# Neighbour search of a sparse graph: column codes written to PSUM by TensorE from a transposed adjacency, in place of a GpSimd multiply and TensorE transposes

## The chip, the core and the metric

The kernel runs on one core of one Trainium2 chip. The time is the device time of one execution in microseconds (us), from the start of the program to the end of its last engine. The engines are PE (TensorE, matmuls; PEld is its weight load), DVE (VectorE), ACT (ScalarE), POOL (GpSimd) and SP (SyncE, which here only issues DMAs). Each runs its own list of instructions in order and waits on semaphores. Matmul results land in PSUM, eight banks of 512 f32 numbers per partition; PE, ACT and DVE can reach it.

## The reference, cut to what matters

Four layers of a graph network run over 3327 nodes of 256 features. `adj` holds about 8 neighbours per node besides the node itself. Three of the four layers are attention over the neighbours of each node:

```python
x, adj            # (3327, 256) f32; (3327, 3327) int32, 0.24% of ones, and a diagonal of ones
qkv = layer_norm(x, g1, be1) @ w_qkv
scores = einsum('nhd,mhd->hnm', q, k) * SCALE
scores = where(adj != 0, scores, -inf)
x = x + einsum('hnm,mhd->nhd', softmax(scores), v).reshape(n, 256) @ w_proj + b_proj
x = x + gelu(layer_norm(x, g2, be2) @ w1 + b1) @ w2 + b2
```

The second layer is a mean over the neighbours, weighted by one score per node, which the kernel computes with the transposed adjacency as a matrix of zeros and ones.

## The kernel before

Nodes are padded to 3328, which is T = 26 tiles of 128. The program is a sequence of blocks; in each, the five engines run one function. The first block (`first_sync`, `first_pe`, `first_act`, `first_dve`, `first_pool`) turns the adjacency into a list of up to 24 neighbours per node, stores the transposed adjacency in one-byte numbers for the second layer, computes the first layer's q, k and v, and sorts the nodes by the length of their lists. The blocks after it gather the neighbours' rows by these lists, and do the rest of the four layers. The change touches the first block alone; the second layer's block differs in the start value of one semaphore count.

For each tile t of 128 nodes the first block does this.

- SP loads 128 rows of `adj` (`adj_rows`, int32, 3328 columns, two buffers; L404). The next load into a buffer waits until ACT has read it (`rows_bf`).
- ACT turns the rows into bf16 zeros and ones (`adj_rows_bf`, two buffers; `adjacency_rows`, L476).
- POOL multiplies each of the 13 segments of 256 columns by the numbers 1 to 256 (`found`, which lies in the space of `w_and_w`; L680). It waits until DVE has searched the tile two before (`searched`).
- DVE takes the 8 largest numbers of each segment (MAX8, L511), adds the segment's base (L517, L522, through two `edge_candidates` buffers), takes out the node's own number (L526), takes the 24 largest of the 104 candidates in three rounds of MAX8 and MATCH_REPLACE8 (L533, L538), and counts them (L543, L547).
- PE transposes the 26 squares of the bf16 rows into PSUM (L448), ACT copies them out as one-byte numbers (L495, the tile `adj_transposed_tile` or, for odd tiles, `x_plus_bias`), and SP stores them (L418). PE counts each node's edges with 26 matmuls of one column (L458), and ACT keeps the counts (L487). They are compared with the counts of the lists at the end: if a list does not hold all edges, a flag sends the program through a dense path.

Between these stand the stages of the first layer's q, k and v, for pairs of tiles: DVE takes the statistics (L229 to L237, in the gaps between the MAX8s) and normalises (L254, L255), POOL computes the reciprocal deviation (L263, L265), PE turns the pair (`qkv_turn`, L281) and multiplies it by `w_qkv` (L305: per tile two matmuls with 512 columns and two with 256, in f32, which the profile shows as two records each), ACT copies the results out (L286 to L330) and SP stores them (L339, L340). A plan gives for each step of the loop over t which of these stages stand in it: for an odd step `v1` of the last pair, then `qkv_turn` and `qk0`, for an even one `v0` and `qk1`. The node features are loaded by ACT's queue (L468), two pairs at the start and eleven in step 1.

After the last tile, `sort_by_degree` (L553 to L599) computes each node's place by list length on DVE, POOL scatters the lists to their places with 26 indirect DMAs (L686), they are loaded again, and `lists_by_place` makes row numbers of them. Every later block waits for that.

## Time and profile before

| what | value |
|---|---|
| time, median of 3 runs | 2154.69 us (2149.68 to 2160.43) |
| profiled execution: its time, its span | 2155.97 us, 2154.2 us |
| busy over the span | PE 70%, DVE 72%, ACT 32%, POOL 54% |
| first search (MAX8) on DVE | 17.64 us |
| last tile's list done, sort begins (L553) | 367.62 us |
| places known (L599), first scatter on POOL | 382.31 us, 382.80 us |
| first gather of the next block | 429.59 us |
| TensorE's granted clock, 100 to 300 us | 0.67 of full |
| DMA engines, 100 to 300 us | busy 0.52, 187 GB/s |

The first block takes about 425 of the 2154 us. Busy shares over the span say little about it, since the later blocks have other limits; so all that follows is read from windows and timelines of the first 385 us. A clock of 0.50 in a window is TensorE at 1.2 GHz, 1.00 is 2.4 GHz, and what lies between is a mean of both levels. The DMA share is the mean of 16 engines.

### The profile page before, as it was taken

How to read it: one execution, taken by the hardware profiler on the slowest of the kernel's cores; microseconds unless marked ns; L12 is line 12 of the kernel's file. 1: busy time of each engine (PE TensorE's matmuls, PEld its weight loads, DVE VectorE, ACT ScalarE, POOL GpSimd, SP SyncE). 2: the span in 40 equal slices, each digit the busy share in tenths (PEclk: the TensorE clock that was granted, in tenths of full speed). 3: DMA queues.
4: the chain of work that ended last, by engine and by line, in shares of the span. 5: the costliest groups of instructions: out<-in, count | busy, mean ns of one | idle time of the engine just before them, and what ended most of it. 6: DMA issues, size and time to landing. Idle time of an engine off the chain costs nothing. (4 is left out here: it accounts for less than half of the span.)

```text
span 2154.2 us, 23350 instructions
## 1 busy us (share of the span) xinstructions
PE 1498.6 (70%) x7150; PEld 1106.1 (51%) x7150; DVE 1548.9 (72%) x3743; ACT 686.1 (32%) x1211; POOL 1173.1 (54%) x1196
## 2 busy tenths in 40 slices
PE   3665555117987888739981788888887178878886
PEld 2433333005765666637750566666665046656665
DVE  6999999148778887326644878888751388889881
ACT  5655553002432333212330243244332023223321
POOL 7544552475777666003437566767621737667640
PEclk9766666557888999969995799899999579989988
DMA  9555541184666555044438566756621736576530
GB/s 332 202 195 198 198 166 56 33 289 130 192 182 192 178 173 169 9 133 137 169 126 282 150 191 198 208 186 207 202 67 73 265 124 190 171 196 186 179 112 10
DMA packets 126566, 358.56 MB, mean 166 GB/s; under 512 B 29076, under 2 KB 46744, under 8 KB 123096
## 3 DMA queue, kind: packets, MB, share of 16 engines
q0 software_dynamic: 68336, 223.81, 34.3%
q1 hardware_dynamic: 52872, 129.48, 17.0%
q10 hardware_dynamic: 5216, 3.58, 0.6%
q8 instruction: 64, 1.05, 0.2%
q14 instruction: 78, 0.64, 0.1%
HBM read 293.40 MB, written 63.39 MB: 166 GB/s over the span
## 5 line engine op out<-in xcount | busy, mean ns | idle before, releaser
L1330 POOL DMA_INDIRECT gathered_edges<-node_rows,neighbour_rows x693 | 701.0, 1012 | 214.3 <-issue 199.2
L1050 PE MATMUL ps_a<-gathered_edges,identity_f 128*128 128x256 f32 x882 | 323.3, 482 | 364.2 <-DVE gathered_edges L1216 268.5
L1050 PEld LDWEIGHTS ps_a<-gathered_edges,identity_f 128*128 128x128 f32 x882 | 178.5, 229 | 461.8 <-DVE gathered_edges L1216 285.4
L1084 PE MATMUL ps_w<-ff_input_transposed,w_and_w 128*128 128x256 f32 x1248 | 308.2, 404 | 8.1 <-ACT ff_input_transposed L287 8.1
L1096 PE MATMUL ps_o<-w_and_w,ff_hidden 128*128 128x256 f32 x1248 | 292.9, 387 | 0.0
L305 PE MATMUL ps_o<-w_qkv,qkv_input_transposed 128*128 128x512 f32 (+1 forms) x624 | 274.9, 585 | 21.5 <-issue 20.2
L1084 PEld LDWEIGHTS ps_w<-ff_input_transposed,w_and_w 128*128 128x128 f32 x1248 | 255.5, 207 | 50.2 <-ACT ff_input_transposed L287 10.9
L1178 DVE TENSOR_TENSOR query_times_key<-gathered_edges 128x512 f32<-128x512 f32 (+1 forms) x441 | 270.1, 616 | 15.2 <-DMA gathered_edges<-node_rows,neighbour_rows 7.2
L1184 DVE TENSOR_REDUCE edge_scores<-query_times_key 128x16 f32<-128x512 f32 (+1 forms) x441 | 268.3, 610 | 2.5
L1216 DVE TENSOR_TENSOR gathered_edges<-gathered_edges,ps_q 128x512 f32<-128x512 f32 (+1 forms) x441 | 267.5, 607 | 2.9 <-ACT ps_q L1126 2.0
L1096 PEld LDWEIGHTS ps_o<-w_and_w,ff_hidden 128*128 128x128 f32 x1248 | 237.3, 193 | 40.4 <-issue 9.0
L680 POOL TENSOR_TENSOR w_and_w<-adj_rows_bf,column_in_segment 128x3328 bf16<-128x3328 bf16 x26 | 168.6, 6487 | 108.7 <-DVE edge_candidates L511 97.1
L263 POOL TENSOR_SCALAR reciprocal_deviation<-mean_and_variance 128x2 f32<-128x2 f32 x91 | 25.7, 283 | 346.7 <-DVE mean_and_variance L237 346.1
L305 PEld LDWEIGHTS ps_o<-w_qkv,qkv_input_transposed 128*128 128x128 f32 x624 | 134.9, 229 | 106.4 <-issue 96.4
L1147 ACT ACTIVATE ff_hidden<-ps_w,bias_and_norm_columns 128x256 f32<-128x256 f32 x312 | 127.8, 471 | 154.0 <-PE ps_w L1084 153.5
L1126 ACT ACTIVATE ps_q<-exponents 128x72 f32<-128x72 f32 (+4 forms) x78 | 18.7, 240 | 490.9 <-DVE exponents L1205 490.7
L1225 DVE TENSOR_TENSOR gathered_edges<-gathered_edges 128x256 f32<-128x256 f32 x330 | 139.6, 423 | 9.3
L522 DVE TENSOR_TENSOR edge_candidates<-edge_candidates 128x104 f32<-128x104 f32 x26 | 136.2, 5239 | 0.9
L448 PE MATMUL ps_w<-identity_bf,adj_rows_bf 128*128 128x128 bf16 x676 | 63.2, 255 | 95.7 <-ACT x_plus_bias L495 48.9
L511 DVE MAX8 edge_candidates<-w_and_w 128x8 f32<-128x256 bf16 x338 | 115.7, 409 | 17.6 <-POOL w_and_w L680 17.6
L281 PE MATMUL ps_t<-identity_f,normalised 128*128 128x128 f32 x312 | 65.1, 347 | 62.0 <-DVE normalised L255 61.5
L448 PEld LDWEIGHTS ps_w<-identity_bf,adj_rows_bf 128*128 128x128 bf16 x676 | 48.2, 114 | 104.9 <-ACT x_plus_bias L495 53.0
(171 smaller groups left out, 1933.0 us busy)
## 6 DMA issues: line engine op xcount, KB each, us to landing
adj_rows<-adj_in SPq DMA_DIRECT2D x26, 1664.0 KB, 7.4
node_rows<-kvq_to_store SPq DMA_DIRECT2D x52, 384.0 KB, 2.5
gathered_edges<-node_rows,neighbour_rows POOLq DMA_INDIRECT x693, 3.8
adj_transposed_in<-adj_transposed SPq DMA_DIRECT2D x26, 416.0 KB, 3.2
own_rows_by_place<-kvq_to_store SPq DMA_DIRECT2D x26, 384.0 KB, 3.1
gathered_edges<-own_rows_by_place SPq DMA_DIRECT2D x26, 384.0 KB, 4.4
node_rows<-x_nodes SPq DMA_DIRECT2D x52, 128.0 KB, 2.6
w_and_w<-L_w SPq DMA_DIRECT2D x6, 1024.0 KB, 13.4
```

Source lines behind the costliest of these rows:

```text
L305: m = pe.matmul(ps_o[:, c0 // 512, 0:c1 - c0], h1T[:, k, i * P:(i + 1) * P], w_qkv[:, k, c0:c1], start=(k == 0), stop=(k == KD - 1))
L522: dve.tensor_tensor(cand[:, 0, :], cand[:, 0, :], cand[:, 1, :], ALU.add).then_inc(vec.sem, vec.one())
L680: pool.tensor_tensor(found[b].rearrange("p (s c) -> p s c", c=SEGMENT), adj_b_2[b].rearrange("p (s c) -> p s c", c=SEGMENT), iota_s[:].uns ...
L1050: pe.matmul(ps_a[:, 0:D], identf[:], ring[:, k % RING, 0, D:2 * D], start=(j == 0), stop=(j == duos[t] - 1)).then_inc(S["spread"], 1)
L1084: m = pe.matmul(ps_w[:, c % 2, j * 2 * P:(j + 1) * 2 * P], w_1[:, k, f * P:(f + 1) * P], h2T[:, k, :], start=(k == 0), stop=(k == KD - 1))
L1096: m = pe.matmul(ps_o[:, 1, i * D:(i + 1) * D], ffh[:, f, i * P:(i + 1) * P], w_2[:, f, :], start=False, stop=(i == 1 and f == KF - 1))
L1147: a = act.activation(ffh[:, f, :], src, ACT.Gelu_apprx_tanh, bias=cols[:, cb1 + f:cb1 + f + 1])
L1178: dve.tensor_tensor(prod[:, k % 2, 0:n, :], ring[:, k % RING, 0:n, 0:D], q, ALU.mult).then_inc(S["product"], 1)
L1184: dve.tensor_reduce(score[:, t % 2, first_slot(j) * HEADS:(first_slot(j) + n) * HEADS], prod[:, k % 2, 0:n, :].rearrange("p i (h c) -> p ( ...
L1216: last = dve.tensor_tensor(v, v, w.unsqueeze(3).to_broadcast([P, n, HEADS, HD]), ALU.mult)
L1225: last = dve.tensor_tensor(of[:, 0, :], of[:, 0, :], of[:, 1, :], ALU.add)
L1330: pool.indirect_dma_start(ring[:, k % RING, i, :], None, halves_d[table], bass.IndirectOffsetOnAxis(ap=nbr_row[:, t, c:c + 1], axis=0)).th ...
```

## The change

The host hands over the adjacency a second time, transposed and laid out tile by tile (`adj_by_target_tile`): row p of tile t holds, for each of the 26 squares m, the edges from source node 128m + p to the 128 target nodes of tile t. `adj_in` is now read for its diagonal alone.

- SP loads one such tile (`adj_by_target`, three buffers; as many bytes as before). ACT turns it into one-byte zeros and ones (`at_st`, `adj_transposed_tile`, three buffers; `edges`), and SP stores just that. The transposes, ACT's copies out of PSUM, the counting matmuls and the kept counts are gone.
- PE multiplies each square (as weights, one byte) by a diagonal matrix of 128 column codes (`codes`, bf16). The result in PSUM is, for each target node, the code of every source column where there is an edge, and zero elsewhere. Four squares fill one bank (a fill); seven fills make a tile, of which the last holds two squares. Four banks take turns, the two of `ps_q` and the two of `ps_w`. In the square on the diagonal a second matmul subtracts one, which makes the node's own number negative.
- The codes are bit patterns, rising with the column number: 0x2001 + column, read as bf16. DVE takes the 8 largest of each 256 columns from PSUM (two MAX8 per fill), so the candidates are global numbers, and neither a base nor the node's own number has to be dealt with. The 24 largest are taken by a chain (`best_of`) whose steps stand between the MAX8s of the next tile. Counting moves into one pair of instructions over all tiles ahead of the sort.
- A full list or a segment with eight edges now raises the flag of the dense path, in place of the compared counts.
- PE's q, k and v stages stand between the fills, one after every second fill, in place of between the transposes and the counts.
- POOL keeps the constants, the reciprocal deviations and the scatters. DVE makes the diagonal matrices at the start (28 instructions of 128 columns).

```diff
-            adj_i = sbuf("adj_rows", [P, 2, NP], I32, ph)
-            found = [w_ff[:, c:c + NP // 2].bitcast(BF16) for c in (0, KD * FF)]
+            adj_i = sbuf("adj_by_target", [P, 3, NP], I32, ph)
+            at_st = sbuf("adj_transposed_tile", [P, 3, NP], F8, ph)
+            codes = sbuf("column_codes_on_diagonals", [P, NP], BF16, ph)
+            fill_banks = [ps_q[:, 0, :], ps_q[:, 1, :], ps_w[:, 0, :], ps_w[:, 1, :]]
...
                 def load_adjacency(t):
-                    if t >= 2:
-                        sync.wait_ge(S["rows_bf"], t - 1)
-                    sync.dma_start(adj_i[:, t % 2, :], adj_d[t * P:(t + 1) * P, :]).then_inc(S[f"adj_landed_{t % 2}"], 16)
+                    if t >= 3:
+                        sync.wait_ge(S["edges_f8"], t - 2)
+                    sync.dma_start(adj_i[:, t % 3, :], by_target_d[t]).then_inc(S[f"adj_landed_{t % 3}"], 16)
...
-                        sync.wait_ge(S["at_evicted"], NG * (t + 1))
-                        sync.dma_start(adjT_d[t], at_st_2[t % 2]).then_inc(S[f"adjT_moved_{t % 2}"], 16)
+                        sync.wait_ge(S["edges_f8"], t + 1)
+                        sync.dma_start(adjT_d[t], at_st[:, t % 3, :]).then_inc(S[f"adjT_moved_{t % 3}"], 16)
...
+                        for n, m0 in enumerate(FILLS):
+                            bank = fill_banks[(NF * t + n) % 4]
+                            if NF * t + n >= 4:
+                                pe.wait_ge(S["searched"], NF * t + n - 3)
+                            for m in range(m0, min(m0 + 4, T)):
+                                block = at_st[:, t % 3, m * P:(m + 1) * P]
+                                c = pe.matmul(bank[:, (m - m0) * P:(m - m0 + 1) * P], block, codes[:, m * P:(m + 1) * P],
+                                              start=True, stop=(m != t))
+                                if m == t:
+                                    c = pe.matmul(bank[:, (m - m0) * P:(m - m0 + 1) * P], identb[:], minus[:], start=False, stop=True)
+                            c.then_inc(S["numbered"], 1)
+                            if n % 2 == 1 and rest:
+                                qkv_pe(pe, "first", 0, *rest.pop(0))
...
+                def edges(t):
+                    act.wait_ge(S[f"adj_landed_{t % 3}"], 16 * (t // 3 + 1))
+                    if t >= 3:
+                        act.wait_ge(S["numbered"], NF * (t - 2))
+                        act.wait_ge(S[f"adjT_moved_{t % 3}"], 16 * (t // 3))
+                    act.activation(at_st[:, t % 3, :], adj_i[:, t % 3, :], ACT.Sign, saturate=False).then_inc(S["edges_f8"], 1)
...
                 def neighbours(t):
+                    for n in range(NF):
+                        f = NF * t + n
+                        dve.wait_ge(S["numbered"], f + 1)
+                        k = 2 * n
+                        for half in range(2 if k + 1 < SEGS else 1):
+                            d = dve.max(cand[:, t, 8 * (k + half):8 * (k + half) + 8],
+                                        fill_banks[f % 4][:, half * SEGMENT:(half + 1) * SEGMENT])
+                            if half == 1 or k + 1 >= SEGS:
+                                d.then_inc(S["searched"], 1)
+                            bg.advance()
...
                 def sort_by_degree():
+                    dve.tensor_scalar(is_edge[:], rec[:, :, 2:], 0.0, None, ALU.is_gt).then_inc(vec.sem, vec.one())
...
+                    dve.tensor_reduce(found_n[:], is_edge[:], AX_X, ALU.add).then_inc(vec.sem, vec.one())
...
                 for t in range(T):
-                    pool.wait_ge(S["rows_bf"], t + 1)
-                    if t >= 2:
-                        pool.wait_ge(S["searched"], t - 1)
-                    pool.tensor_tensor(found[b].rearrange("p (s c) -> p s c", c=SEGMENT), adj_b_2[b].rearrange("p (s c) -> p s c", c=SEGMENT),
-                                       iota_s[:].unsqueeze(1).to_broadcast([P, SEGS, SEGMENT]), ALU.mult).then_inc(S["numbered"], 1)
                     if t % 2 == 1:
                         reciprocal_deviation(pool, 1)
```

How the instructions stand on the engines, at the two places that matter. On DVE before, the list of one tile (L517 to L547) is a chain behind the tile's thirteen MAX8s (L511), and each link waits for the one ahead of it:

```order
L511 MAX edge_candidates<-w_and_w 128x8 x13
L517 SCALAR_TENSOR_TENSOR edge_candidates<-edge_candidates,segment_base 128x104
L522 TENSOR_TENSOR edge_candidates<-edge_candidates 128x104
L526 MATCH_REPLACE edge_candidates<-own_number,edge_candidates 128x104
L533 MAX node_and_neighbours<-edge_candidates 128x8
L538 MATCH_REPLACE edge_candidates<-node_and_neighbours,edge_candidates 128x104
L533 MAX node_and_neighbours<-edge_candidates 128x8
L538 MATCH_REPLACE edge_candidates<-node_and_neighbours,edge_candidates 128x104
L533 MAX node_and_neighbours<-edge_candidates 128x8
L543 TENSOR_SCALAR is_edge<-node_and_neighbours 128x24
L547 TENSOR_REDUCE edges_found<-is_edge 128x1
```

On DVE now, the last five links alone are left (L512, L517 of the new file), each behind a MAX8 of the next tile (L500), which reads PSUM:

```order
L512 MAX node_and_neighbours<-edge_candidates 128x8
L500 MAX edge_candidates<-ps_q 128x8
L517 MATCH_REPLACE candidates_left<-node_and_neighbours,edge_candidates 128x104
L500 MAX edge_candidates<-ps_w 128x8
L512 MAX node_and_neighbours<-candidates_left 128x8
L500 MAX edge_candidates<-ps_w 128x8
L517 MATCH_REPLACE candidates_left<-node_and_neighbours,candidates_left 128x104
L500 MAX edge_candidates<-ps_w 128x8
L512 MAX node_and_neighbours<-candidates_left 128x8
```

The links of the chain are the same; the adding of the base, the taking out of the own number and the counting are gone from it.

On PE before, in an odd step, the q, k and v stages stand in one run between the tile's last transposes (L448) and its counts (L458):

```order
L448 MATMUL ps_w<-identity_bf,adj_rows_bf_2 128x128
L305 MATMUL ps_o<-w_qkv,qkv_input_transposed 128x256 [waits o1_free,t_free,w_qkv]
L305 MATMUL ps_o<-w_qkv,qkv_input_transposed 128x256
L281 MATMUL ps_t<-identity_f,normalised 128x128 [waits t_free,xn]
L281 MATMUL ps_t<-identity_f,normalised 128x128 x3
L305 MATMUL ps_o<-w_qkv,qkv_input_transposed 128x512 [waits o0_free,t_free,w_qkv]
L305 MATMUL ps_o<-w_qkv,qkv_input_transposed 128x512
L458 MATMUL ps_q<-all_ones,x_plus_bias 128x1 [waits counts_kept,at_evicted]
```

On PE now, they stand between fills (L451), and every fill waits for DVE (`searched`):

```order
L305 MATMUL ps_o<-w_qkv,qkv_input_transposed 128x256
L451 MATMUL ps_q<-column_codes_on_diagonals,adj_transposed_tile 128x128 [waits searched]
L451 MATMUL ps_q<-column_codes_on_diagonals,adj_transposed_tile 128x128 x3
L451 MATMUL ps_w<-column_codes_on_diagonals,adj_transposed_tile 128x128 [waits searched]
L451 MATMUL ps_w<-column_codes_on_diagonals,adj_transposed_tile 128x128 x3
L281 MATMUL ps_t<-identity_f,normalised 128x128 [waits t_free,xn]
L281 MATMUL ps_t<-identity_f,normalised 128x128 x3
L451 MATMUL ps_w<-column_codes_on_diagonals,adj_transposed_tile 128x128 [waits searched]
L451 MATMUL ps_w<-column_codes_on_diagonals,adj_transposed_tile 128x128 x3
L451 MATMUL ps_q<-column_codes_on_diagonals,adj_transposed_tile 128x128 [waits searched]
L451 MATMUL ps_q<-column_codes_on_diagonals,adj_transposed_tile 128x128 x3
L305 MATMUL ps_o<-w_qkv,qkv_input_transposed 128x512 [waits o0_free,t_free,w_qkv]
```

So PE can be four fills ahead of DVE, and a stage of q, k and v that waits for ACT (`t_free`, `o0_free`) holds up the fills behind it.

## Rows read from the trace of the kernel before

**Rows 1.** Windows: us, busy us (instructions) by engine, granted clock, DMA share, GB/s.

```profile
164.00:172.00 8.00, 7.54 (x60) 5.06 (x60) 7.73 (x25) 4.51 (x8) 1.29 (x1) 0.66 0.90 332
...
100.00:300.00 200.00, 116.74 (x871) 72.98 (x870) 195.19 (x413) 105.48 (x140) 97.33 (x28) 0.67 0.52 187
...
4.00:10.00 6.00, 0.00 (x0) 0.00 (x0) 0.00 (x0) 2.11 (x1) 4.24 (x82) 1.00 1.01 425
...
1800.00:2050.00 250.00, 205.63 (x833) 160.46 (x832) 216.63 (x509) 79.54 (x133) 172.89 (x177) 0.90 0.62 185
```

**Rows 2.** Groups of instructions, 0 to 382 us: busy us, mean ns, idle before.

```profile
L680 POOL TENSOR_TENSOR w_and_w<-adj_rows_bf,column_in_segment 128x3328 bf16<-128x3328 bf16 x26 | 168.6, 6487 | 108.7 <-DVE edge_candidates L511 97.1 <-ACT adj_rows_bf L476 11.6
...
L522 DVE TENSOR_TENSOR edge_candidates<-edge_candidates 128x104 f32<-128x104 f32 x26 | 136.2, 5239 | 0.9
...
L511 DVE MAX8 edge_candidates<-w_and_w 128x8 f32<-128x256 bf16 x338 | 115.7, 409 | 17.6 <-POOL w_and_w L680 17.6
```

**Rows 3.** Timeline, 158 to 188 us: start us, duration us, instruction, idle before.

```profile
158.80 6.50 POOL L680 TENSOR_TENSOR w_and_w<-adj_rows_bf,column_in_segment 128x3328 bf16<-128x3328 bf16 x1 [2.29 <-DVE edge_candidates L511]
158.99 6.43 DVE L522 TENSOR_TENSOR edge_candidates<-edge_candidates 128x104 f32<-128x104 f32 x1
...
172.24 6.49 POOL L680 TENSOR_TENSOR w_and_w<-adj_rows_bf,column_in_segment 128x3328 bf16<-128x3328 bf16 x1 [6.95 <-DVE edge_candidates L511]
...
187.10 6.50 POOL L680 TENSOR_TENSOR w_and_w<-adj_rows_bf,column_in_segment 128x3328 bf16<-128x3328 bf16 x1 [2.29 <-DVE edge_candidates L511]
```

**Rows 4.** Timeline of DVE, 150 to 159 us.

```profile
150.95 0.27 DVE L533 MAX8 node_and_neighbours<-edge_candidates 128x8 f32<-128x104 f32 x1
...
152.59 0.18 DVE L543 TENSOR_SCALAR is_edge<-node_and_neighbours 128x24 f32<-128x24 f32 x1
...
152.89 0.40 DVE L254 TENSOR_SCALAR normalised<-x_nodes,mean_and_variance,reciprocal_deviation 128x256 f32<-128x256 f32 x1
...
153.54 0.42 DVE L511 MAX8 edge_candidates<-w_and_w 128x8 f32<-128x256 bf16 x1
...
155.32 3.33 DVE L511 MAX8 edge_candidates<-w_and_w 128x8 f32<-128x256 bf16 x10
```

**Rows 5.** Groups of DVE, 430 to 2154 us: one input in PSUM, none.

```profile
L1247 DVE TENSOR_TENSOR attention_pair<-ps_a,denominators 128x256 f32<-128x256 f32 x78 | 32.5, 417 | 28.5 <-PE ps_a L1050 28.5
...
L1225 DVE TENSOR_TENSOR gathered_edges<-gathered_edges 128x256 f32<-128x256 f32 x330 | 139.6, 423 | 9.3
```

**Rows 6.** Timeline of PE, at four places.

```profile
10.92 1.89 PE L448 MATMUL ps_w<-identity_bf,adj_rows_bf 128*128 128x128 bf16 x16 [10.92 <-ACT adj_rows_bf L476]
...
165.26 4.89 PE L305 MATMUL ps_o<-w_qkv,qkv_input_transposed 128*128 128x256 f32 x8
...
170.64 1.05 PE L448 MATMUL ps_w<-identity_bf,adj_rows_bf 128*128 128x128 bf16 x16
...
358.10 2.83 PE L305 MATMUL ps_o<-w_qkv,qkv_input_transposed 128*128 128x256 f32 x8
```

**Rows 7.** DMA issues, whole span: count, KB each, us from issue to landing.

```profile
adj_rows<-adj_in SPq DMA_DIRECT2D x26, 1664.0 KB, 7.4
node_rows<-kvq_to_store SPq DMA_DIRECT2D x52, 384.0 KB, 2.5
...
node_rows<-x_nodes SPq DMA_DIRECT2D x52, 128.0 KB, 2.6
...
adj_transposed<-adj_transposed_tile SPq DMA_DIRECT2D x13, 416.0 KB, 5.5
```

**Rows 8.** Timeline of ACT and its queue, start of the program.

```profile
7.89 2.98 ACT L476 ACTIVATE adj_rows_bf<-adj_rows 128x3328 bf16<-128x3328 int32 x1 [4.79 <-DMA adj_rows<-adj_in]
...
19.58 14.19 ACTq L468 DMA_DIRECT2D x_nodes<-x_in  x11
```

**Rows 9.** Timeline, the sort and the first scatter.

```profile
367.62 0.18 DVE L553 CAST node_and_neighbours<-diagonal 128x26 f32<-128x26 int32 x1
...
382.80 1.24 POOL L686 DMA_INDIRECT eighbour_lists_by_degree<-node_and_neighbours,place_of_node_int  x1 [28.20 <-DVE place_of_node_int L599]
```

More of the change, by code:

```diff
@@ L393, in graph_layers @@
             place_i = sbuf("place_of_node_int", [P, T], I32, ph)
-            GROUPS = list(range(0, T, 8))
-            NG = len(GROUPS)
-            N_CONST = 16 + sum(c < NB for c in slots)
+            FILLS = list(range(0, T, 4))
+            NF = len(FILLS)
+            N_CODES = 4
+            N_CONST = 13 + sum(c < NB for c in slots)
+            fill_banks = [ps_q[:, 0, :], ps_q[:, 1, :], ps_w[:, 0, :], ps_w[:, 1, :]]
             plan = schedule("first", [(2 * g + o, stage, g) for g in range(PAIRS) for o, stage in
@@ L450, in first_pe @@
-                    for stage, g in plan.get(t, []):
-                        if stage not in ("qkv_norm", "qkv_normalise"):
-                            qkv_pe(pe, "first", 0, stage, g)
-                    if t < T:
-                        pe.wait_ge(S["at_evicted"], NG * (t + 1))
-                        if t > 0:
-                            pe.wait_ge(S["counts_kept"], t)
-                        for m in range(T):
-                            c = pe.matmul(ps_q[:, 1, 0:1], at_st_2[b][:, m * P:(m + 1) * P], ones[:, 0:1], start=(m == 0), stop=(m == T - 1))
-                        c.then_inc(S["counted"], 1)
+                        pe.wait_ge(S["edges_f8"], t + 1)
@@ L460, in first_pe @@
+                    for stage, g in rest:
+                        qkv_pe(pe, "first", 0, stage, g)
                     if t == T:
@@ L530, in neighbours, with best_of @@
+                def best_of(t):
+                    nbr = rec[:, t, 2:]
+                    dve.wait_ge(S["searched"], NF * (t + 1))
                     for r in range(NB // 8):
-                        a, b = (1, 2) if r % 2 == 0 else (2, 1)
-                        dve.wait_ge(vec.sem, m)
-                        dve.max(nbr[:, 8 * r:8 * r + 8], cand[:, a, :]).then_inc(vec.sem, vec.one())
+                        of = cand[:, t, :] if r == 0 else left[:, (r - 1) % 2, :]
+                        dve.max(nbr[:, 8 * r:8 * r + 8], of).then_inc(vec.sem, vec.one())
@@ L622, in lists_by_place @@
                     dense_test_dve(dve, over[:].rearrange("p t c -> p (t c)"))
+                dve.wait_ge(S["constants"], N_CODES)
+                dve.tensor_scalar(code_f[:], code_i[:], 16, None, ALU.logical_shift_left).then_inc(vec.sem, vec.one())
+                dve.wait_ge(vec.sem, vec.n)
+                for m in range(T):
+                    dve.tensor_scalar(codes[:, m * P:(m + 1) * P], identf[:], code_f[:].bitcast(F32)[:, m:m + 1], None,
+                                      ALU.mult).then_inc(S["codes"], 1)
+                dve.tensor_copy(identb[:], identf[:]).then_inc(S["codes"], 1)
+                dve.tensor_scalar(minus[:], identf[:], -1.0, None, ALU.mult).then_inc(S["codes"], 1)
                 dve.wait_ge(S["constants"], N_CONST)
@@ L1400, in gat_layer @@
                 LATE = ("mean0", "turn_mean")
-                moved_before = [T // 2, T // 2, 0]
+                moved_before = [len(range(b, T, 3)) for b in range(3)]
                 def adj_landed(engine, t):
```

135 lines of the change are left out of this document (40 added, 95 removed).

## The prediction, made before the changed kernel ran

> **What bounds the kernel now.** I read three views, the widest first. The windows show the first block in its steady stretch: between 100 and 300 us DVE is busy 195 of 200 us, PE 117, ACT 105, POOL 97, and the DMA engines 0.52 of the time [rows 1]. So DVE looks like the bound of this block. The groups then show what this busy time is: the costliest group of DVE is not the search (L511, 338 MAX8s of 409 ns) but L522, an addition of 104 numbers with a mean of 5239 ns [rows 2]. A MAX8 over as many numbers takes 0.27 us [rows 4], so some 5 us of each L522 are no work. The timeline shows what they are: L522 starts 0.19 us behind POOL's multiply and ends with it, 6.43 against 6.50 us [rows 3]. DVE stands still while POOL multiplies. And POOL starts only when DVE has searched the tile two before (idle 6.95 and 2.29 us, released by L511 [rows 3]), just where DVE comes to L522. The two take turns: two tiles take 187.10 - 158.80 = 28.3 us, 14.15 us per tile, 26 tiles up to the sort at 367.6 us [rows 3, 9].
>
> The Trainium skill, GPSIMD Engine Reference (Specifications), says that GpSimd's SBUF interfaces are shared with VectorE and that it contends with DVE instructions that have two SBUF inputs. The overlap above is this case, and shows that here it is a full stop.
>
> **The change, part by part.** POOL's multiply goes, and with it 6.43 - 0.27 = 6.15 us of waiting per tile on DVE. That alone would leave 8.0 us per tile. What is left on DVE, per tile:
> - Thirteen MAX8s. Ten in a row take 3.33 us [rows 4], so one costs 0.333 us, and thirteen 4.33. They now read f32 from PSUM in place of bf16 from SBUF. The nearest rows: a TENSOR_TENSOR of 128x256 with an input in PSUM takes 417 ns, one without 423 [rows 5]. I add nothing.
> - The chain of three MAX8s and two MATCH_REPLACEs. From the first to the instruction behind it takes 152.59 - 150.95 = 1.64 us when each waits for the last [rows 4]. Between other MAX8s the waits are covered; I take 1.2 us, with 1.1 and 1.64 as bounds.
> - Normalise, 153.54 - 152.89 = 0.65 us per pair, and the statistics, (155.32 - 153.54) less three MAX8s = 0.78 us per pair [rows 4]: 0.72 us per tile, unchanged.
>
> The sum is 6.25 us, between 6.1 and 6.7. The base, the own number and the counting cost nothing any more.
>
> On that first item the Trainium skill speaks against the change: VectorE: DVE Perf Modes (The TRN2 errata) gives 120 cycles plus the elements for a PSUM source and 58 plus the elements for an SBUF source, 62 cycles or 65 ns more per instruction. By that, thirteen MAX8s are 0.84 us dearer and the DVE's tile is an estimated 7.1 us. Rows 5 show no such difference, so I keep 6.25 in the sum; if the rule held, the case in which DVE sets a pace of 6.4 us would be out.
>
> PE loses the 26 transposes and the 26 counting matmuls per tile and gets 27 matmuls of 128 bf16 columns. Sixteen transposes of the same width take 1.89 us at the slow pace and 1.05 at the fast one [rows 6]: 27 take 3.2 or 1.8 us. The q, k and v stages stay: one tile's share of L305 is eight records, 4.89 us slow or 2.83 us fast, and half a turn, by its columns a twelfth of that, 0.4 or 0.2 us. PE's tile is 8.5 us slow and 4.8 us fast. The granted clock is a mean of 0.67 now [rows 1], with PE waiting 83 of 200 us. If PE had to run at 8.5 us per tile it would never be idle; in a later stretch where it is busy 206 of 250 us its clock is 0.90 [rows 1]. So I take a clock of about 0.85, between the two, and 4.8 / 0.85 = 5.7 us per tile.
>
> ACT has the Sign activation, 2.98 us [rows 8], and the unchanged evictions of q, k, v and of the turn; the four copies from PSUM of each tile go. That is under 5 us per tile.
>
> DMA moves the same bytes in less time. Per tile 1664 + 416 + 384 + 128 = 2592 KB, 2.65 MB [rows 7]. The rate with the engines full: 187 / 0.52 = 360 GB/s, 332 / 0.90 = 369, and 425 for loads alone [rows 1]. I take 370, since a third of the bytes are stores: 7.2 us per tile, with 6.2 and 7.4 as bounds. **This is more than any engine needs, so the transfers set the pace.** That they can stay full: SP issues the load of tile t + 3 when ACT has read tile t, so two loads (about 14 us of transfers with the stores between) are queued while ACT converts a third. ACT's wait for `adjT_moved` and `kv_stored` costs nothing by itself, as these stores lie in the same queue just behind a load that it needs anyway.
>
> The other rule that bears on this is in DMA: Bandwidth & Descriptors (Where 436 GB/s comes from): about 358 GB/s per core from HBM when both cores of a pair stream. The loads alone ran at 425, above it [rows 1]. At 358 the transfers of the block would take an estimated 6 us more than in my sum.
>
> The sum: 26 x 2.65 = 69.0 MB, the node features 3328 x 1 KB = 3.4 MB, w_qkv (256 x 768 x 4 bytes) 0.8 MB: 73.2 MB / 370 = 198 us. Behind the last load stand only stores, four of 416 KB and about six of 512 KB, 4.9 MB or 13 us, so the last tile lands at about 186 us. Then Sign 3.0, the last tile on DVE 6.4, the chain without cover 1.6: 197 us. Three engines and the queue are then all busy 0.7 to 1.0 of the time, in order and waiting for each other; for that I add 9 us (5%, chosen, between nothing and the case of PE below). DVE's list of the last tile is done at **206 us, where it is 367.6 now** [rows 9].
>
> At the start, DVE makes the codes, 28 instructions of 128 columns. At the 0.33 us of a 256-column normalise each [rows 4] that is at most 9.2 us from about 2.8 us on, while the first tile is converted at 10.9 us [rows 8]: hidden, or late by 1 us. ACT's queue is held for 14.2 us by the eleven loads of features [rows 8]. It now converts tiles 0 to 2 ahead of them; DVE needs 3 x 6.4 us from 11.5 us for these and would wait from about 31 to 37 us. The transfers run on meanwhile, so this costs nothing as long as they set the pace, and about 6 us where DVE does.
>
> Behind the tiles: the sort gets two instructions over all tiles, 1.4 us (the sort takes 15.2 us with some twenty [rows 9], a mean of 0.7). From the first scatter on, everything is as before, and PE's last q, k, v stages keep their place ahead of the end of the scatters. POOL's wait before the scatter (28.2 us, [rows 9]) is for the sort and moves with it.
>
> Gain: 367.6 - 206 - 1.4 = 160 us. The profiled execution took 2155.97 us, 1.3 above the median of the runs: 2155.97 - 160.2 - 1.3 = **1995 us**.
>
> **The rivals.**
> - DVE sets the pace, because the transfers reach the 425 of loads alone (73.2 / 425 = 172 us). Then 11.5 + 26 x 6.25 + 6 + 1.6 = 182 us, and without the wait behind the features 176: a gain of 184 to 190, 1965 to 1971 us. For it: rows 1 at 4 to 10 us. Against: that window has no stores. 0.13.
> - PE sets the pace at the slow clock: 11 + 26 x 8.5 + 3 = 235 us, a gain of 131, 2024 us. For it: L305 ran slow in the middle of the block, and the fills wait for DVE, which breaks PE's work up. Against: a full PE gets its clock back. A part of the time at each gives 2012 to 2040. 0.20.
> - The waits chain up, 9 to 13 us per tile, as each stage of PE holds the fills behind it and ACT converts behind its evictions: 11 + 26 x 11 = 297 us, 2086 us. Four fills cover 6.25 x 4 / 7 = 3.6 us of DVE, a slow `qk` stage takes 3.3 us (two thirds of 4.89), so it is just covered. 0.13 for all between 2040 and 2143.
> - Slower than before: the ring of four banks covers nothing, and PE and DVE take turns as POOL and DVE do now. 8.5 + 6.25 = 14.75 us per tile, 11 + 383 = 394 us to the sort, 28 more than before with the 1.4 us of the sort, 2183 us. It decides from (367.6 - 1.4 - 14) / 26 = 13.5 us per tile on. Against: only the first MAX8 of a fill waits, and the fill two ahead is free long before. With the case that the change doesn't do what it says, a list or segment that raises the flag of the dense path: in the inputs the fullest segment has 6 edges of 8 and the longest list 20 of 24. 0.03 and 0.01.
>
> **How the numbers follow.** The forecast, transfers at 6.9 to 7.9 us per tile, 1980 to 2012 us, has 0.50. The range takes in the DVE case and the PE case and the nearest of the chained one: 1965 to 2045. A measurement of this kernel can tell 0.5%, 11 us, from no change; faster by more 0.95, within 0.01, slower 0.04.
>
> **What would show it.** DVE's L500 at a mean near 410 ns (480 if PSUM costs more). No DVE instruction of 5 us. The sort's first instruction near 206 us, and the loads of tiles an even 7.2 us apart, with DMA share above 0.9 and 350 to 380 GB/s between 50 and 180 us. If the share is 0.8 or less there, the transfers are not the bound: then either ACT waits for PE with a clock near 0.6 (the PE case), or DVE is busy above 0.95 (the DVE case). TensorE's clock should rise from 0.67 to 0.8 or more. The forecast is wrong if loads queued behind each other slow down with the stores, or if DVE waits for fills while PE waits for `t_free`.

## The result, and the profile after

| | before | after |
|---|---|---|
| median, same chip | 2156.06 us (4 runs) | 1998.78 us (4 runs, 1992.88 to 1999.08) |
| ratio | | 0.9258, 95% interval 0.9237 to 0.9280 |
| profiled execution, span | 2154.2 us | 1997.0 us |
| sort begins | 367.62 us [rows 9] | 203.08 us |
| places known (last step of the sort) | 382.31 us | 219.04 us |
| first gather of the next block | 429.59 us | 270.84 us |

The kernel is 157 us faster (7.4%). At the places the gain is 163.3 us; 6 us of it are given back behind them.

The first block is best read in windows, as in [rows 1] (us, busy us and instructions of PE, PEld, DVE, ACT, POOL, then granted clock, DMA share, GB/s):

```profile
30.00:45.00 15.00, 2.55 (x21) 2.49 (x21) 3.37 (x13) 5.58 (x2) 0.00 (x0) 1.00 1.06 398
...
60.00:90.00 30.00, 24.94 (x178) 16.56 (x176) 28.73 (x110) 19.73 (x25) 1.85 (x4) 0.94 0.99 364
90.00:120.00 30.00, 23.03 (x159) 14.63 (x156) 24.77 (x95) 17.45 (x21) 1.85 (x4) 0.89 1.01 393
120.00:150.00 30.00, 22.34 (x151) 14.37 (x149) 25.19 (x98) 18.10 (x21) 1.85 (x4) 0.89 1.00 369
150.00:180.00 30.00, 22.73 (x159) 14.13 (x158) 25.18 (x97) 17.85 (x22) 1.85 (x4) 0.94 0.99 373
```

The DMA engines are full in every stretch, 0.99 to 1.06, where [rows 1] show 0.52. DVE is busy 0.83 of the time from 90 to 180 us. From 30 to 45 us it does almost nothing, and the DMA engines run on. TensorE's clock is a mean of 0.89 to 0.94, where it was 0.67.

The queue of SP shows the pace. These are three issues of adjacency loads in a row (start us, duration us):

```profile
100.83 0.76 SPq L406 DMA_DIRECT2D adj_by_target<-adj_by_target_tile  x1
...
108.28 1.31 SPq L406 DMA_DIRECT2D adj_by_target<-adj_by_target_tile  x1
...
115.35 1.68 SPq L406 DMA_DIRECT2D adj_by_target<-adj_by_target_tile  x1
```

Ten intervals from 100.83 to 173.00 us take 7.2 us each, where a tile took 14.15 us [rows 3]. The DMA view from 50 to 170 us (KB each, median us from issue to landing):

```profile
DMA packets 9637, 44.80 MB, mean 373 GB/s; under 512 B 1070, under 2 KB 3185, under 8 KB 7462
...
adj_by_target<-adj_by_target_tile SPq DMA_DIRECT2D x17, 1664.0 KB, 13.6
```

A load of the same 1664 KB landed 7.4 us after its issue before [rows 7] and takes 13.6 us now. At one load every 7.2 us that is about two loads in flight.

The groups of DVE up to 200 us (busy us, mean ns, idle before them and what ended it), to be read beside L511 and L522 of [rows 2]:

```profile
L500 DVE MAX8 edge_candidates<-ps_q 128x8 f32<-128x256 f32 x169 | 65.7, 413 | 30.2 <-PE ps_q L451 15.1 <-PE ps_q L454 11.6 <-DMA x_nodes<-x_in 3.5
L500 DVE MAX8 edge_candidates<-ps_w 128x8 f32<-128x256 f32 x167 | 64.5, 413 | 4.5 <-PE ps_w L451 4.3
L512 DVE MAX8 node_and_neighbours<-candidates_left 128x8 f32<-128x104 f32 x50 | 12.4, 249 | 0.0
...
L255 DVE TENSOR_SCALAR normalised<-x_nodes,mean_and_variance,reciprocal_deviation 128x256 f32<-128x256 f32 x12 | 4.9, 406 | 0.0
```

No instruction of 5 us is left. A MAX8 that reads f32 from PSUM takes 413 ns; from bf16 in SBUF it was 409 [rows 2].

Behind the tiles (timeline: start, duration):

```profile
203.08 0.48 DVE L526 TENSOR_SCALAR is_edge<-node_and_neighbours 128x624 f32<-128x624 f32 x1
...
219.04 0.18 DVE L576 TENSOR_SCALAR place_of_node_int<-block_of_node_f 128x26 int32<-128x26 f32 x1
219.53 1.21 POOL L662 DMA_INDIRECT eighbour_lists_by_degree<-node_and_neighbours,place_of_node_int  x1 [25.52 <-DVE place_of_node_int L576]
...
261.67 0.38 POOL L353 PARTITION_ALL_REDUCE dense_needed<-dense_needed  x1 [9.37 <-DVE dense_needed L356]
270.84 1.19 POOL L1301 DMA_INDIRECT gathered_edges<-node_rows,node_of_place  x1 [8.79 <-issue]
...
298.71 0.43 DVE L1267 CAST bias_first_part<-bias_rows 128x512 bf16<-128x512 f32 x1 [36.47 <-DMA w_and_w<-L_w]
```

The sort takes 15.96 us where it took 14.69. The last row is the next thing to look at: in the next block DVE waits 36.47 us for weights, while the gathers that it could work on have been running for 28 us.

### The profile page after: what moved, and what is told of

It is laid out like the page before. It is cut to its first block and busy times, and to the rows that moved or that the text cites. A ratio compares the mean times of both kernels' runs of the same rounds, so it can differ in the third digit from the quotient of the medians.

```text
span 1997.0 us, 21691 instructions
## 1 busy us (share of the span) xinstructions
PE 1433.0 (72%) x6500; PEld 1064.0 (53%) x6500; DVE 1375.2 (69%) x3617; ACT 601.4 (30%) x1081; POOL 1005.3 (50%) x1167
## 5 line engine op out<-in xcount | busy, mean ns | idle before, releaser
L305 PE MATMUL ps_o<-w_qkv,qkv_input_transposed 128*128 128x512 f32 (+1 forms) x624 | 241.0, 521 | 20.8 <-issue 19.8
L305 PEld LDWEIGHTS ps_o<-w_qkv,qkv_input_transposed 128*128 128x128 f32 x624 | 117.1, 201 | 91.4 <-issue 85.3
L1242 DVE TENSOR_TENSOR x_nodes<-ps_w,x_nodes 128x512 f32<-128x512 f32 x39 | 26.9, 690 | 99.9 <-PE ps_w L1043 99.9
L286 ACT ACTIVATE ff_input_transposed<-ps_t,bias_and_norm_columns 128x256 f32<-128x256 f32 x39 | 21.9, 561 | 238.5 <-PE ps_t L281 238.5
L326 ACT ACTIVATE kvq_to_store<-ps_o 128x256 f32<-128x256 f32 x78 | 29.9, 383 | 200.5 <-PE ps_o L305 173.6
L500 DVE MAX8 edge_candidates<-ps_q 128x8 f32<-128x256 f32 x171 | 66.3, 413 | 30.2 <-PE ps_q L451 15.1
L476 ACT ACTIVATE adj_transposed_tile<-adj_by_target 128x3328 fp8e4<-128x3328 int32 x26 | 77.3, 2977 | 27.4 <-issue 16.7
## 6 DMA issues: line engine op xcount, KB each, us to landing
adj_by_target<-adj_by_target_tile SPq DMA_DIRECT2D x26, 1664.0 KB, 13.6
```

Of the source, the lines that this page charges most:

```text
L305: m = pe.matmul(ps_o[:, c0 // 512, 0:c1 - c0], h1T[:, k, i * P:(i + 1) * P], w_qkv[:, k, c0:c1], start=(k == 0), stop=(k == KD - 1))
L476: act.activation(at_st[:, t % 3, :], adj_i[:, t % 3, :], ACT.Sign, saturate=False).then_inc(S["edges_f8"], 1)
L500: d = dve.max(cand[:, t, 8 * (k + half):8 * (k + half) + 8], fill_banks[f % 4][:, half * SEGMENT:(half + 1) * SEGMENT])
```

## The experiments

Runs that share a chip are compared with the kernel before on that chip: 2159.99 us for e1 to e4, 2157.58 for e5 to e8, 2160.00 for e9 to e12. Where a kernel was timed once, the start of the sort, and not the total, is what is read.

### Do the transfers set the pace? Half of each adjacency load

```diff
-sync.dma_start(adj_i[:, t % 3, :], by_target_d[t])
+c0, c1 = (0, NP) if t < 3 else (0, NP // 2) if t < PAIRS else (NP // 2, NP)
+sync.dma_start(adj_i[:, t % 3, c0:c1], by_target_d[t][:, c0:c1])
```

> The changed kernel, but from tile 3 on only the half of each adjacency tile that holds the diagonal is loaded (832 KB in place of 1664); the other half of the buffer keeps an older tile's edges, and the flag of the dense path is held at zero. So the lists are other lists of about the same length, and all engines have the same instructions. Theory A (transfers set the pace of 7.2 us per tile): a tile now moves 1.80 MB, 4.8 us at 373 GB/s, so the pace falls to what DVE and the waits allow, 6.3 to 6.8 us; the sort starts at 180 to 190 us in place of 203, and the DMA share falls to about 0.75. Theory B (DVE, PE and ACT waiting for each other in order set the pace, and the full DMA share is only queueing): the sort starts at 201 to 205 us, loads still 7.2 us apart.

Measured: the sort begins at 185.19 us in place of 203.08, the total is 1979.48. A window:

```profile
90.00:120.00 30.00, 24.82 (x187) 16.65 (x186) 28.67 (x110) 19.28 (x25) 1.85 (x4) 0.97 0.88 290
```

The share falls to 0.88 here and 0.83 from 50 to 170 us, where about 0.75 was expected, and DVE rises to 0.96. Fifteen intervals between loads, 62.98 to 154.03 us, have a mean of 6.07 us, nearly all of it DVE's own work, against 7.2 us of transfers in the kernel after. So the transfers are the bound there, and DVE stands 1.1 us per tile behind them.

### The same by moving bytes behind the last tile

```diff
 sync.dma_start(rows_d[table][...][..., 0:3 * D], kv_st[:, i, :])
-sync.dma_start(rows_d[table][...][..., 3 * D:], x[:, t, :])
...
+if t == T + 1:     # behind the last tile, all 26 together
+    for i in range(T):
+        sync.dma_start(rows_d[0][...][..., 3 * D:], x[:, i, :])
```

> The changed kernel, but the 26 stores of the node features next to the k and v rows (128 KB each) are issued after the last tile in place of one in each step. Same result, same bytes. Theory A (transfers set the pace): a tile moves 2.52 MB in place of 2.65, 6.8 us in place of 7.2; the sort starts 8 to 9 us earlier, at 194 to 196 us, and the whole kernel takes 1990 us against 1999. Theory B (waits among the engines set it): the sort stays at 203 us and the time is that of the changed kernel, 1999.

Measured: 1986.32 us (1984.52 to 1990.18, 5 runs), ratio 0.9201 (0.9180 to 0.9221), sort at 192.95. This kernel computes the same; it moves 3.4 MB out of the stretch, 9 us at 373 GB/s, and 10.1 us come out at the sort, where 8 to 9 were expected. DVE is busy 28.2 of 30 us from 90 to 120 us, with the DMA share still at 1.01.

### GpSimd's multiply put back into the kernel after

```diff
 for t in range(T):
+    pool.wait_ge(S["edges_f8"], t + 1)
+    pool.tensor_tensor(w_ff[...], w_ff[...], codes[:], ALU.mult)   # nobody reads it
```

> The changed kernel, and POOL multiplies two bf16 tiles of 3328 columns for every tile, as before, but on numbers that nobody uses and nobody waits for. Theory P (what POOL's multiply costs is the SBUF interface that it shares with DVE): the MAX8s and MATCH_REPLACEs stay at 0.41 and 0.25 us, but L254 and L255, once per pair, wait for POOL's multiply to end, with a mean of 2 to 6 us; about 1 us per tile is slack, so the sort starts at 210 to 235 us. Theory D (the old cost was only that DVE and POOL waited for each other's results): no DVE instruction grows, the sort starts at 203 us.

Measured: 2053.11 us, sort at 263.24, 60.2 later. Groups of DVE, 60 to 200 us:

```profile
L500 DVE MAX8 edge_candidates<-ps_q 128x8 f32<-128x256 f32 x104 | 40.7, 418 | 5.3 <-PE ps_q L451 5.3
...
L255 DVE TENSOR_SCALAR normalised<-x_nodes,mean_and_variance,reciprocal_deviation 128x256 f32<-128x256 f32 x8 | 28.1, 3513 | 0.0
L254 DVE TENSOR_SCALAR normalised<-x_nodes,mean_and_variance,reciprocal_deviation 128x256 f32<-128x256 f32 x8 | 23.3, 2908 | 0.0
```

The timeline shows one pair beside POOL:

```profile
124.70 13.04 POOL L662 TENSOR_TENSOR w_and_w<-w_and_w,olumn_codes_on_diagonals 128x3328 bf16<-128x3328 bf16 x2
125.93 5.43 DVE L254 TENSOR_SCALAR normalised<-x_nodes,mean_and_variance,reciprocal_deviation 128x256 f32<-128x256 f32 x1
131.27 6.62 DVE L255 TENSOR_SCALAR normalised<-x_nodes,mean_and_variance,reciprocal_deviation 128x256 f32<-128x256 f32 x1
```

L254 ends at 131.36, with the first multiply (124.70 and half of 13.04), and L255 runs through the whole second one. MAX8 stays at 418 ns (413 without the multiply). So the multiply stops DVE with nobody depending on its result, but only in some instructions. An f32 TENSOR_SCALAR has one tensor input and still stops. The Trainium skill, GPSIMD Engine Reference (Key points), says that VectorE contends "in a 2-port perf mode or with two SBUF inputs"; here L522 of [rows 3] is the second kind and L254 would be the first, though no run shows in which mode it ran.

The sort starts later than the 210 to 235 us that were expected. The mean of L254 and L255 lies in the expected range, 3.27 us up to the sort, but the 26 of them together last 85.1 us, 75 more than at 0.40 us each. Added to the 185.19 us of e1, in which DVE was nearly full, that is an estimated 260 us, against 263.24 measured: DVE with its stops has become the bound.

### GpSimd's multiply taken out of the kernel before

Here DVE searches the rows of zeros and ones themselves, so that the lists are wrong; the transposes, their copies and the counts stay.

```diff
-pool.wait_ge(S["rows_bf"], t + 1)
...
-pool.tensor_tensor(found[b]..., adj_b_2[b]..., iota_s[:]..., ALU.mult)
...
-fb = found[t % 2]
+fb = adj_b_2[t % 2]
```

> The kernel before, but POOL's multiply is left out and DVE searches the bf16 zeros and ones themselves. The lists are then wrong (each segment gives its first column), of about the same length, and the flag of the dense path is held at zero. It is the one part of the change that the prediction prices at 6.15 us per tile. Theory P: L522 falls from 5239 to about 270 ns, DVE needs 8.0 us per tile, and ACT with its evictions about as much; the pace is 8.0 to 9.5 us and the sort starts at 220 to 255 us. So most of the 164 us comes with this part. Rival (the transposes, evictions and counts that the change also drops are as important): the pace stays above 10.5 us, the sort starts after 285 us.

Measured: 2096.04 us, sort at 309.52, so 58 us of the 164.5 and not over 110. L522 has fallen to 267 ns as expected, and DVE is busy only two thirds of the time (window of DVE alone), but it waits (us in total, times, longest; 60 to 300 us):

```profile
120.00:150.00 30.00, 20.16 (x75) 0.62 0.65 239
```

```profile
DVE normalised L254 <- PE ps_t L281: 78.1, 10, 8.3
ACT kvq_to_store L326 <- PE ps_o L305: 64.6, 20, 3.9
...
PE ps_w L448 <- ACT x_plus_bias L495: 31.9, 15, 3.0
PE ps_w L448 <- ACT adj_transposed_tile L495: 30.4, 10, 3.0
```

PE waits for ACT's copies of the transposed squares, ACT for PE's q and k, and DVE for the turn behind both. The Sign of ACT (L476) waits for DVE's search in this edit, but ACT is never idle ahead of it in this stretch, so that wait does not set the pace. The pace is read from the steady stretch, at the step that opens the count of each list:

```profile
113.10 0.18 DVE L543 TENSOR_SCALAR is_edge<-node_and_neighbours 128x24 f32<-128x24 f32 x1
...
208.72 0.18 DVE L543 TENSOR_SCALAR is_edge<-node_and_neighbours 128x24 f32<-128x24 f32 x1
```

Between these stand eight tiles, 11.95 us each: a second limit of the kernel before, 2.2 us below the 14.15 of the first.

### The other half alone: the transposes taken out of the kernel before

The two results, 58 us down by taking the multiply out and 60 up by putting it in, also fit a simple sum of two costs, and a sum and two limits differ in the run that was missing.

```diff
-for m in range(min(8, T - m0)):
-    tr = pe.transpose(view[...], adj_b_2[b][...], identb[:])
...
-    c = pe.matmul(ps_q[:, 1, 0:1], at_st_2[b][...], ones[:, 0:1], ...)
...
-act.activation(at_st_2[t % 2][...], ps_w[:, n % 2, :]..., ACT.Copy, saturate=False)
```

> The kernel before with its PE transposes of the adjacency, their ScalarE evictions and the PE counts left out (the transposed tile that is stored holds ones, so the graph attention's numbers are not the reference's; the flag is held at zero), and the GpSimd multiply kept. The run without the multiply fell by only 60 us, with DVE busy 20 of 30 us. Theory M (two limits, one behind the other): DVE stalled behind the multiply sets 14.15 us per tile, the transposes with their evictions would set about 11.9 us alone, and the later of the two counts. Then this run moves little: sort start 350 to 368 us, total 2135 to 2156. Theory A (the two costs add, as 2156 to 2096 without the multiply and 1999 to 2053 with one added to the kernel after would also have it): sort start 255 to 275, total 2045 to 2065.

Measured: 2166.32 us (10 runs), ratio 1.0039 (1.0021 to 1.0057): no gain, a loss of 8.7 us. POOL's multiplies in the steady stretch, and DVE's group from 60 to 340 us:

```profile
152.37 6.47 POOL L653 TENSOR_TENSOR w_and_w<-adj_rows_bf,column_in_segment 128x3328 bf16<-128x3328 bf16 x1 [6.95 <-DVE edge_candidates L481]
167.21 6.50 POOL L653 TENSOR_TENSOR w_and_w<-adj_rows_bf,column_in_segment 128x3328 bf16<-128x3328 bf16 x1 [2.30 <-DVE edge_candidates L481]
180.66 6.47 POOL L653 TENSOR_TENSOR w_and_w<-adj_rows_bf,column_in_segment 128x3328 bf16<-128x3328 bf16 x1 [6.95 <-DVE edge_candidates L481]
```

```profile
L492 DVE TENSOR_TENSOR edge_candidates<-edge_candidates 128x104 f32<-128x104 f32 x21 | 134.9, 6421 | 0.7
```

Two tiles take 180.66 - 152.37 = 28.29 us, 14.15 per tile to the hundredth, as in [rows 3], and L492 here waits out the whole multiply as L522 did. The sum of two costs falls and the two limits stand. The 8.7 us are lost early, before the steady stretch: the sort starts at 376.04 us, 8.4 later, and by the tile of the multiply at 73.70 us before (82.10 here) all of it is there. What exactly costs them stays open; this kernel also fills two buffers on POOL before its first multiply, which begins 2.9 us later.

### The kernel after once more, the weights early, and both

The second edit lets SP load the first layer's five main weights at the end of the first block. It can, because after the change nothing of that block lies in `w_and_w`; in the kernel before, the multiply's results did.

```diff
 # first_sync, behind the last tile
+load_main_weights(sync, 0)      # w_proj, cols, rows, w1, w2
 sync.wait_ge(S["scattered"], 16 * T)
...
 # entry of the next block
-sync.dma_start(w_proj[:], ...)  # and four more
+if L > 0:
+    load_main_weights(sync, L)
```

> The kernel after, unchanged, beside the next two on one chip: 1992 to 2002 us, sort start 201 to 205 us. The stretch from the flag to the first gather, 4.21 us before and 8.79 us in the profile of after: if it belongs to the changed program it is 8 to 9 us again; if it varies from one execution to the next, as 4.21 us in the run with the added multiply suggests, it lies anywhere between 4 and 9 us.

Measured: 1998.77 us (5 runs), sort at 203.17, and 7.81 us in front of the first gather.

> The kernel after with the first layer's main weights (five loads, w_ff among them) issued by SP at the end of the first phase and no longer at the entry of the next block. Theory W (the changed kernel no longer holds anything in w_ff, and DVE's first 36 us in the next block are spent on these loads): the next block's first products start about 20 us sooner and 10 to 25 us of it reach the end: 1974 to 1989. Rival (DVE's wait there is for the gathers, which POOL issues one by one at 1.26 us, and not for the weights): 1995 to 2002, no change.

Measured: 1984.40 us, 14.4 less than the kernel after beside it. DVE's timeline:

```profile
272.69 0.43 DVE L1171 TENSOR_TENSOR query_times_key<-gathered_edges 128x256 f32<-128x256 f32 x1 [6.10 <-DMA gathered_edges<-node_rows,node_of_place]
274.72 0.69 DVE L1171 TENSOR_TENSOR query_times_key<-gathered_edges 128x512 f32<-128x512 f32 x1 [1.60 <-DMA gathered_edges<-node_rows,neighbour_rows]
```

The first product starts at 272.7 us, where in the kernel after the bias casts ahead of it begin only at 298.71. DVE then waits for the gathers, 1 to 3 us at a time, so less than the 28 us can be gained there; about half of them reaches the end.

> The same with the 26 feature stores behind the last tile, which alone gave 1986. If the two are independent (theory W): 1962 to 1978. If the gathers and not the weights are waited for: 1983 to 1989. If the late stores and the weight loads meet behind the last tile and delay the scatters: above 1986, sort start unchanged at 193 but the first gather later than 260.

Measured: **1975.78 us** (1971.68 to 1977.27, 5 runs), ratio 0.9146 (0.9120 to 0.9171), 23 us below the kernel after: of the kernels that compute the whole, the fastest of this study. The parts alone were 12.5 and 14.4, 27 together. The 4 us between are not clear of the spread: e8 itself ranges over 5.6 us, and e2 ran on another chip.

These runs also show how far one profile's start of the sort can be trusted. The kernel after, e6 and e7 have the same instructions up to there, and start the sort at 203.08, 203.17 and 201.56 us; e2 and e8, also alike, at 192.95 and 195.01. So a difference of 2 us or less in one profile says nothing.

### The feature loads from another queue

```diff
 # first_act
-if t == 1:
-    load_nodes(range(2, PAIRS), S["x_landed_1"])
 # first_pool
+for g in range(2, PAIRS):
+    pool.dma_start(x[:, 2 * g:2 * g + 2, :], x_d[...])
```

> The kernel after with its last 11 feature loads (12 MB-class transfers of node pairs) issued from POOL's queue at the start and not from ScalarE's, which held its third and fourth Sign until 39.4 us and left DVE busy 3.4 of the 15 us from 30 to 45. Theory A (the DMA engines are full from the first load to the last, share 0.99 to 1.06 in each stretch, so what waits inside it costs nothing): sort start 201 to 205, total 1994 to 2002. Rival (the 12 us that DVE loses there are lost for good): sort start 190 to 194, total 1984 to 1990.

The text on record calls these loads "12 MB-class", which is a slip: they are 256 KB each. Measured: 2001.09 us (4 runs), ratio 0.9262 (0.9235 to 0.9290), sort at 203.68: no difference. But the hold did not go. ACT in the kernel after, and here:

```profile
19.79 19.50 ACTq L468 DMA_DIRECT2D x_nodes<-x_in  x11
39.42 5.84 ACT L476 ACTIVATE adj_transposed_tile<-adj_by_target 128x3328 fp8e4<-128x3328 int32 x2 [16.66 <-issue]
```

```profile
36.63 2.98 ACT L476 ACTIVATE adj_transposed_tile<-adj_by_target 128x3328 fp8e4<-128x3328 int32 x1 [13.36 <-DMA adj_transposed<-adj_transposed_tile]
```

> Weights early, feature stores late (1976 together) and the feature loads from POOL's queue. If the transfers still set the pace with the stores gone: sort start 192 to 196, 1970 to 1978. If DVE (busy 0.92 to 0.97 there) has become the bound, the 12 us that it loses from 30 to 45 us come back in part: sort start 184 to 189, total 1964 to 1970.

Measured: 1978.04 us, ratio 0.9154 (0.9132 to 0.9177), sort at 194.49: no difference from the 1975.78 of the same kernel without this edit.

> Half of each adjacency tile loaded from tile 3 on (the lists are then wrong) and the feature loads from POOL's queue. With half tiles alone the sort started at 185.2 with DVE busy 30 of 30 us. If DVE is the bound there, ScalarE's hold at 20 to 39 us costs it those 12 us and they come back: sort start 171 to 176. If they do not come back (184 to 186), something else than ScalarE's held Signs keeps DVE idle from 30 to 45 us.

Measured: sort at 186.87 us, where 171 to 176 was expected. ACT's row says why:

```profile
34.16 6.00 ACT L477 ACTIVATE adj_transposed_tile<-adj_by_target 128x3328 fp8e4<-128x3328 int32 x2 [10.61 <-DMA adj_transposed<-adj_transposed_tile]
```

The Sign of tile 3 writes into the buffer of tile 0, whose store has to be done first. The queue of SP shows where that store stood:

```profile
11.15 17.09 SPq L407 DMA_DIRECT2D adj_by_target<-adj_by_target_tile  x1
28.28 0.43 SPq L421 DMA_DIRECT2D adj_transposed<-adj_transposed_tile  x1
```

Tile 0's Sign ended at 11.12 us, but its store was issued only at 28.28: SP was held for 17.09 us by the issue of the load ahead of it. In the kernel after, that issue took 8.37 us, while ACT's queue was held for 19.50. So the edit moved the hold from ACT's queue to SP's, at a time when the DMA engines are full and 2.9 MB of features stand among the transfers. Fewer bytes or a fourth buffer `at_st` might close the gap; neither was tried.

### Two banks in place of four

```diff
-fill_banks = [ps_q[:, 0, :], ps_q[:, 1, :], ps_w[:, 0, :], ps_w[:, 1, :]]
+fill_banks = [ps_q[:, 0, :], ps_q[:, 1, :]]
```

> The kernel after with two PSUM banks for the fills in place of four. Theory A with room behind it: PE and DVE take turns with one fill of slack less, about 7.0 to 7.4 us per tile against the transfers' 7.2: sort start 203 to 212, total 1997 to 2008. Rival of the prediction (turn-taking in the ring decides): 7.8 to 9.3 us per tile, sort start 218 to 250, total 2014 to 2046.

Measured: 1998.16 us (4 runs), ratio 0.9251 (0.9227 to 0.9276), sort at 207.48. The wait view from 60 to 170 us says that PE waits longer for DVE than in the kernel after (14.4 us there, over both pairs of banks), and that it costs DVE little (11.6 us there):

```profile
PE ps_q L451 <- DVE edge_candidates L500: 27.2, 62, 0.8
...
DVE edge_candidates L500 <- PE ps_q L451: 12.3, 20, 1.2
```

Taking turns costs 4.4 us at the sort, more than the 2 us by which equal kernels differ there, and nothing that the total shows. The prediction's rival of a ring that covers nothing has no force even with half the ring.

## Why the prediction came out as it did

The forecast was 1995 us, measured were 1998.78. Part of this closeness is luck, as two misses cancel: the lists were done 3 us sooner than forecast, and 6 us were lost behind the places.

- **What bounds the kernel before, and POOL's multiply.** The stop of DVE behind POOL sets 14.15 us, and e5 shows it: without transposes, copies and counts the pace stays. Here stands a step that missed: "That alone would leave 8.0 us per tile." Taken out alone (e4), the multiply leaves 11.95 us per tile, since a chain of PE and ACT stands right behind. I had read the windows by busy time, PE 117 and ACT 105 of 200 us [rows 1], and taken both to have room. They do not: they wait for each other. The step did not enter the sum, because the change takes the second limit away too. Had it moved the multiply and kept the transposes, the same reading would have promised 100 us too much.
- **DVE's tile, 6.25 us (6.1 to 6.7).** e1, in which DVE is busy 0.96 of the time, has 6.07. The three rounds are better covered than I took. The surcharge for PSUM, by which the Trainium skill, VectorE: DVE Perf Modes (The TRN2 errata), made the tile 7.1 us, is not there: 413 against 409 ns. The trace disagrees with that page for MAX8, as it did for the TENSOR_TENSORs of [rows 5].
- **PE's tile, 5.7 us.** Busy 68.1 us from 90 to 180 us, in which 12.5 tiles go: 5.4. The clock, 0.89 to 0.94 where 0.85 was taken, is the reason. PE's two forms of L305, in the groups from 60 to 170 us:

```profile
L305 PE MATMUL ps_o<-w_qkv,qkv_input_transposed 128*128 128x512 f32 x64 | 35.6, 684 | 9.3 <-issue 9.3
...
L305 PE MATMUL ps_o<-w_qkv,qkv_input_transposed 128*128 128x256 f32 x64 | 18.7, 418 | 0.0
```

In the kernel before, from 60 to 340 us, the same groups are:

```profile
L305 PE MATMUL ps_o<-w_qkv,qkv_input_transposed 128*128 128x512 f32 x84 | 65.0, 919 | 12.4 <-issue 12.4
...
L305 PE MATMUL ps_o<-w_qkv,qkv_input_transposed 128*128 128x256 f32 x84 | 40.9, 640 | 0.0
```

The granted clock is 0.92 from 60 to 170 us, where it was 0.68 from 60 to 340: the engine has its higher level (2.4 GHz) most of the time, without one instruction of L305 changed.

- **Transfers set the pace, 7.2 us per tile at 370 GB/s.** Measured 7.2 us and 373 GB/s; e1 and e2 move the time with the bytes. The Trainium skill, DMA: Bandwidth & Descriptors (Measured), has about 358 GB/s for each of two cores that stream from the same memory. This kernel runs on one core, and ran above that figure, at 364 to 393 over 30 us at a time with 928 of each tile's 2592 KB stores. What a second core would take from it no run here shows.
- **206 us for the last list.** 203.08. The last Sign starts at 189.27 us, where I had the last tile land at about 186, and 13.8 us follow it where I had 11.0. So of the 9 us that I added for engines that wait for each other, a number chosen and not worked out, 6 were needed.
- **The sort, 1.4 us dearer.** 1.27.
- **ACT held by the feature loads, no cost.** The hold was longer than forecast, 19.50 in place of 14.2 us, and cost nothing that the runs show. The prediction had ACT's wait for `adjT_moved` cost "nothing by itself"; e9 and e12 show that this wait is what keeps tile 3 back once ACT's queue is free. So neither run shows the block without the gap, and what it costs where DVE sets the pace stays open.
- **From the first scatter on, everything as before.** This step missed. From the places to the end it is 1771.9 us in the profiled execution of before and 1778.0 in that of after. 4.6 us of it lie between the flag and the first gather, 4.21 and 8.79 us, and DVE's wait for the weights grew by as much, from 32.00 to 36.47 us, so the next block starts later as a whole. The first gather of before and those of e3 and e4:

```profile
429.59 1.19 POOL L1325 DMA_INDIRECT gathered_edges<-node_rows,node_of_place  x1 [4.21 <-issue]
326.42 1.19 POOL L1307 DMA_INDIRECT gathered_edges<-node_rows,node_of_place  x1 [4.21 <-issue]
375.13 1.19 POOL L1320 DMA_INDIRECT gathered_edges<-node_rows,node_of_place  x1 [7.73 <-issue]
```

The stretch goes with GpSimd's multiply. It is 4.20 to 4.21 us in the three kernels that have it (before, e3, e5) and 7.15 to 8.80 us in the eleven that do not (after, e4 and the others). So it is a price of the change, though nothing shows why a block without the multiply is followed by a longer stretch. The last 1.5 us stay open too.

- **The rivals.** DVE's pace (1965 to 1971) would need loads at 425 GB/s; with fewer bytes DVE comes near it (e1). PE at the slow clock, chained waits and turn-taking (e10) did not happen.

So of the gain of 164.5 us to the sort the multiply alone brings 58 and the transposes, copies and counts alone bring nothing; the whole change brings 164.5. It also brings a third load buffer, a list chain that stands between the MAX8s, and another order of PE's stages. No run takes these out, so what they add to the 164.5 is not shown.

## What to carry to other kernels

A busy share shows how much room an engine has only if it does not hand work back and forth with another one; before a price is put on a wait that goes, ask for the waits of the engines that look idle, since the next limit may stand just below the first and not appear at all. An instruction of one engine that takes many times the duration of its kind is to be laid beside the other engines' timeline: here an addition of 104 numbers had the length of GpSimd's multiply. Once the transfers set the pace here, bytes were what counted: two PSUM banks fewer and another queue left the total as it was, 3.4 MB moved behind the last tile gave 12 us, and a buffer that the change sets free let the next block's weights come early for 14 us more.

## What the runs showed that I had not expected

- GpSimd's multiply over two SBUF inputs (6.5 us) stops an f32 TENSOR_SCALAR with one tensor input as fully as one with two (5.43 and 6.62 us in place of 0.40); MAX8 (413 to 418 ns) and MATCH_REPLACE8 (248 to 251 ns) run through it untouched.
- The stretch between the flag and the first gather is 2.9 to 4.6 us longer in every kernel without GpSimd's multiply, although the last multiply lies more than 60 us ahead of it.
